# Two unread fp32 products in each of the first four steps of an attention loop

## The chip, the cores and the metric

The kernel runs on one Trainium2 chip, on all eight of its cores. Each core computes one batch element, with the same program and the same weights; the cores exchange nothing. The time of a run is the device time of the slowest core, in microseconds, and runs are compared by their medians. A core has five engines with a queue of instructions each: TensorE (PE) multiplies matrices into PSUM, VectorE (DVE), ScalarE (ACT) and GpSimd (POOL) work on elements, and SyncE (SP) issues transfers. They wait for one another by semaphores only.

## The reference

For x of 8 x 1024 x 256 (fp32) it computes one layer of attention and one linear layer, each behind a normalisation and with a residual:

```
x = x + attention(layernorm(x))
x = x + (layernorm(x) @ CB.T) * (SCB / 127) + bias
```

The attention has 16 heads of 16 channels and three branches over the same queries (q and k turned by rotary factors): a window of 64 positions, compressed keys and values (64 blocks of 16 positions, weighted sums), and 16 selected positions (the first 8 of the two blocks with the highest mean score). Each branch has a masked softmax of its own. The three results are mixed by gates, softmax(x @ Wg + bg), and multiplied by Wo.

## The kernel before

A core holds 1024 rows, as 8 tiles of 128. Three stages follow one another. The first (projections) normalises, computes q and k in fp32 and turns them into stacks of f16 parts. The second (selection) computes values and gates, picks blocks, and begins with the scores of the first tiles. The third is the loop `attention()`, which takes 17 steps, k = 0 to 16. A step handles 8 of the 16 heads (4 pairs) of one tile: two steps make a tile.

The order of TensorE's work is written by hand, and the engine takes it strictly in that order. In step k it does: the columns of scores against compressed and selected keys (`cs_columns(k)`, L637 and L639), the products of probabilities and values of the step before (`weigh_values(k - 1)`, L662 for the window and L668 to L670 for the rest), the first part of an output (`output_first(k)`: two fp32 transposes, L681, from step 4 on), a transpose of row maxima (`turn_maxima(k + 2)`, L603), row scores of the window for step k + 7 (`row_window`, L484 and L488), the second part of the output (`output_second(k)`: two fp32 products of 256 columns, four records in the trace, L695 in even steps and L705 in odd ones, from step 4 on), the window's columns for the next step (`window_columns(k + 1)`, L616 and L620, or L625 for the first tile) and row scores of compressed keys (`row_cs(k + 3)`, L508 and L510). Nearly all of these are f16 or bf16; those of L662 have 16 or 17 columns, those of L616 64, L484 128.

The other engines follow. ACT takes two exponentials of the window's scores (L863, L864), copies the transposed maxima (L745) and takes two exponentials for the rest (L872, L873). DVE reduces maxima (L1121, L1130, L1131), computes the low half of the window's probabilities (win_lo, L1137), for which `window_columns` of the next step waits since it writes the same PSUM banks, divides and weights (L1143 to L1153), and from step 5 on adds residuals (L1161) and finishes results (L1171). POOL splits maxima (L1285 to L1290), computes the low half of the other probabilities (cs_lo, L1297), which the L668 to L670 of the next step read, and sums branches (L1306, L1308).

PSUM has eight banks. MISC_BANK, the last, takes the output's transposes and products, and before the loop the product of the mean of the ffn weights (L598, fp32, 256 columns, same form as L695).

Of the kernel before, what the change touches and what calls it, by code (L numbers as in the profile page):

```python
# [14 lines left out]
P = 128  # L15
S, D = 1024, 256
# [3 lines left out]
DC = D // P  # L20
# [103 lines left out]
def build(nc, x, xt_d, w_in_d, w_out_d, rows_d, cols_d, pe_d, consts, out):  # L124
    with ExitStack() as ctx:
        def sb(name, shape, dt=F32):
            return ctx.enter_context(nc.sbuf_tensor(name, shape, dt))
# [33 lines left out]
        w_out = sb("w_out", [P, DC, 2 * D])  # L161
# [24 lines left out]
        x_t = sb("x_t", [P, DC, S])  # L186
# [56 lines left out]
        ps = ctx.enter_context(nc.psum_tensor("ps", [P, 8, 512], F32))  # L243

        CK_BANK, CV_BANK, QT_BANK, KT_BANK, MEAN_BANK, SMALL_BANK = 2, 3, 4, 5, 6, 7
        ROW_BANK, CCOL_BANK, WCOL_BANK, OUT_BANK, MISC_BANK = 0, 3, 4, 6, 7
# [122 lines left out]
        def _(pe):  # L369
# [101 lines left out]
            def row_window(i):  # L471
                t = i // 2
                if i == 0:
                    pe.wait_ge(s_late, 16 * LATE)
                    pe.wait_ge(s_qst, T)
                    pe.wait_ge(s_kst, T)
                else:
                    pe.wait_ge(s_rwm, i)
                s = row_window_banks(i)
                for j, pair in pairs_of(i):  # L480
                    for b in range(2):
                        for g in range(2):
                            at = t * P + g * WIN
                            pe.matmul(s[g * WIN:(g + 1) * WIN, b, j * P:(j + 1) * P], q_stack[head_rows(b, KR), pair, at:at + WIN],  # L484
                                      k_stack[head_rows(b, KR), pair, at:at + P], start=j == 0, stop=False, skip_group_check=True)
                if t:
                    for b in range(2):
                        last = pe.matmul(s[:, b].rearrange("p (h k) -> p h k", h=G), queries[head_rows(b, WIN), :],  # L488
                                         band[head_rows(b, WIN), 1:2, :].broadcast_to([WIN, G, P]), start=False, stop=True, skip_group_check=True)
                else:  # L490
                    for g in range(2):
                        for b in range(2):
                            last = pe.matmul(s[g * WIN:(g + 1) * WIN, b].rearrange("p (h k) -> p h k", h=G), queries[head_rows(b, WIN), 0:WIN],
                                             band[head_rows(b, WIN), g:g + 1, :].broadcast_to([WIN, G, P]), start=False, stop=True, skip_group_check=True)
                last.then_inc(s_rw, 1)
# [105 lines left out]
            def turn_maxima(i):  # L601
                pe.wait_ge(s_negp, i + 1)
                pe.transpose(halves_of(slice(0, 48), ROW_BANK, P), neg_parts[:, i % 2].rearrange("p b r a h -> p (b r a h)"), ident_h).then_inc(s_mt_ps, 1)  # L603

            def window_columns(i):
                t = i // 2
                pe.wait_ge(s_mrow[i % 2], 32 * (i // 2 + 1))
                if i:
                    pe.wait_ge(s_lw, i)
                else:  # L610
                    pe.wait_ge(s_rwm, W_EARLY)
                for j, pair in pairs_of(i):
                    for g in range(2):
                        for b in range(2):
                            at = t * P + g * WIN
                            pe.matmul(ps[:, WCOL_BANK + b, j * P + g * WIN:j * P + (g + 1) * WIN], k_stack[head_rows(b, KM), pair, at:at + P],  # L616
                                      q_stack[head_rows(b, KM), pair, at:at + WIN], start=j == 0 and g == 0, stop=False, skip_group_check=True)
                if t:
                    for b in range(2):
                        last = pe.matmul(ps[:, WCOL_BANK + b, :].rearrange("p (h q) -> p h q", h=G), band[head_rows(b, WIN), 1, :],  # L620
                                         queries[head_rows(b, WIN), :].unsqueeze(1).broadcast_to([WIN, G, P]), start=False, stop=True, skip_group_check=True)
                else:
                    for g in range(2):
                        for b in range(2):
                            last = pe.matmul(ps[:, WCOL_BANK + b, :].rearrange("p (h q) -> p h q", h=G)[:, :, g * WIN:(g + 1) * WIN], band[head_rows(b, WIN), g, :],  # L625
                                             queries[head_rows(b, WIN), 0:WIN].unsqueeze(1).broadcast_to([WIN, G, WIN]), start=False, stop=True, skip_group_check=True)
                last.then_inc(s_wcol, 1)

            def cs_columns(i):
                t = i // 2  # L630
                bank = CCOL_BANK
                if i == 0:
                    pe.wait_ge(s_csv, 5)
                else:
                    pe.wait_ge(s_pc, i)
                for j, pair in pairs_of(i):
                    pe.matmul(ps[:, bank, j * P:(j + 1) * P], cs_stack[:, pair].rearrange("p b n -> p (b n)"),  # L637
                              q_stack[:, pair, tile_cols(t)], start=j == 0, stop=False, skip_group_check=True)
                last = pe.matmul(ps[:, bank, :].rearrange("p (h q) -> p h q", h=G), which_pair[:, t, :],  # L639
                                 mask_rows[:, tile_cols(t)].unsqueeze(1).broadcast_to([MR, G, P]), start=False, stop=True, skip_group_check=True)  # L640
                if i >= XG:
                    for j, pair in pairs_of(i):
                        pe.matmul(ps[j * 2 * XB:(j + 1) * 2 * XB, CCOL_BANK - 1, 3 * P:], cs_stack_x[:, pair].rearrange("p b n -> p (b n)"),
                                  q_stack[:, pair, tile_cols(t)], start=True, stop=False, skip_group_check=True)
                    last = pe.matmul(ps[:, CCOL_BANK - 1, 3 * P:], which_x[:, t - FIRST_X, :], mask_rows[:, tile_cols(t)], start=False, stop=True, skip_group_check=True)
                last.then_inc(s_ccol, 1)
# [61 lines left out]
            def output_first(k):  # L708
                t, late = divmod(k - 4, 2)
                if 0 <= t < T:  # L710
                    (turn_x1 if late else turn_attn)(t)

            def output_second(k):
                t, late = divmod(k - 4, 2)
                if 0 <= t < T:
                    (feed_forward if late else project_out)(t)

            def attention():
                for k in range(GROUPS + 1):
                    if k < GROUPS:  # L720
                        cs_columns(k)
                    if k:
                        weigh_values(k - 1)
                    output_first(k)
                    if k + 2 < GROUPS:
                        turn_maxima(k + 2)
                    if k + W_EARLY < GROUPS:
                        row_window(k + W_EARLY)
                    output_second(k)
                    if k + 1 < GROUPS:  # L730
                        window_columns(k + 1)
                    if k + AHEAD < GROUPS:
                        row_cs(k + AHEAD)

            projections()
            selection()
            attention()
            for k in range(GROUPS + 1, GROUPS + 4):
                output_first(k)
# [657 lines left out]
```

## Time and profile before

| | us |
|---|---|
| median of 3 runs | 205.69 (204.64 to 206.57) |
| profiled execution | 203.34 |
| its span, slowest core (core 2) | 201.6 |
| spans of the eight cores | 196.6 to 201.6 |
| PE busy, share of the span | 161.6, 80% |
| DVE / ACT / POOL busy | 125.6 / 104.0 / 100.2 |
| mean granted TensorE clock, cores 2 to 7 | 0.84 to 0.85 |

The profile is of one execution. The span runs from the first instruction to the last on a core. The granted clock is the share of TensorE's full clock: 1.00 stands for 2.4 GHz, 0.50 for 1.2 GHz, and a value between the two is a mean over a stretch with both. Matmuls are pipelined, so their busy times overlap one another, and the length of a piece of work is best taken from start to start. Each fp32 product of 256 columns shows as two records. A row of a view by windows names the stretch in us from the span's start, its length, then the busy time and number of instructions of PE, PE's weight loads, DVE, ACT and POOL in this order, and last the granted clock, the DMA share and GB/s.

### The profile page before, as it was taken

Reading aid. Unit: us, or ns where it says so; the run is one execution under the profiler, and the core shown is the slowest. Engines: PE = TensorE matmul, PEld = TensorE weight load, DVE = VectorE, ACT = ScalarE, POOL = GpSimd, SP = SyncE. Lnnn points to the kernel's source line nnn. Section 1 sums busy time; section 2 is a strip of 40 time slices with the busy share of each in tenths; the row PEclk is TensorE's granted clock in tenths of the full one; section 3 lists DMA queues with packets and bytes.
Section 4 is the critical chain, followed back from the end, with each engine's and each line's share of the span. In section 5 each row is a group of like instructions: output and inputs, shape, how many; then the busy total and the mean of one; then the engine's idle time right before and its main releaser. Section 6 shows DMA issues by size and latency. Waiting matters only on the chain.

```text
span 201.6 us, 5417 instructions; the slowest of 8 cores (196.6 to 201.6 us)
## 1 busy us (share of the span) xinstructions
PE 161.6 (80%) x2210; PEld 101.7 (50%) x2210; DVE 125.6 (62%) x289; ACT 104.0 (52%) x165; POOL 100.2 (50%) x186
## 2 busy tenths in 40 slices
PE   2385766398578994948899999999999999997764
PEld 1132433254356672523556665666666666665332
DVE  0198848548732853474667664989997887564230
ACT  2011635437654463116675545777888887881000
POOL 8649583714310226111534452857576868585302
PEclk9999999979999999695555555999999999996555
DMA  5898000000001204000000000000001010100000
GB/s 83 246 346 212 6 0 3 2 0 0 0 2 45 53 5 109 1 2 6 2 6 6 3 5 6 2 6 4 32 6 32 5 30 6 59 3 26 0 26 26
DMA packets 7766, 7.12 MB, mean 35 GB/s; under 512 B 3077, under 2 KB 6613, under 8 KB 7742
## 3 DMA queue, kind: packets, MB, share of 16 engines
q1 hardware_dynamic: 7742, 6.78, 12.8%
q8 instruction: 17, 0.28, 0.6%
q14 instruction: 7, 0.06, 0.1%
HBM read 4.49 MB, written 1.05 MB: 27 GB/s over the span
## 4 chain that ended last, share of the span: by engine, by line
PE 41%; POOL 6%; issue 3%; ACT 2%; DVE 2%; POOLq 0%; DVEq 0%
PE ps L662 6%; PE ps L695 5%; PE ps L705 4%; PE ps L616 3%; PE ps L681 2%; PE ps L637 2%; PE ps L639 2%; POOL cs_lo L1297 2%; PE ps L484 2%; PE ps L668 2%; PE ps L508 2%; PE ps L620 2%; PE ps L488 2%; PE ps L510 2%; PE ps L669 1%
## 5 line engine op out<-in xcount | busy, mean ns | idle before, releaser
L1297 POOL TENSOR_TENSOR cs_lo<-probs,cs_hi 128x512 f16<-128x512 f32 (+1 forms) x16 | 19.5, 1216 | 22.9 <-ACT probs L873 22.8
L1137 DVE TENSOR_TENSOR win_lo<-ps,win_hi 128x1024 f16<-128x1024 f32 x16 | 19.6, 1224 | 11.9 <-ACT ps L864 11.9
L863 ACT ACTIVATE win_hi<-ps,p_bias,score_scale 128x1024 f16<-128x1024 f32 x16 | 19.3, 1204 | 10.0 <-PE ps L620 7.0
L1121 DVE TENSOR_REDUCE neg_max<-ps 128x8 f32<-128x1024 f32 x16 | 19.5, 1220 | 5.4 <-PE ps L488 4.1
L388 PE MATMUL ps<-w_in,x_t 128*128 128x512 f32 x32 | 18.2, 699 | 3.4 <-DMA w_in<-in_w_in 3.4
L864 ACT ACTIVATE ps<-ps,p_bias,score_scale 128x1024 f32<-128x1024 f32 x16 | 18.7, 1170 | 0.0
L1248 POOL TENSOR_TENSOR rope_s<-qk,tables 128x256 f32<-128x256 f32 x16 | 13.0, 836 | 9.4 <-ACT qk L748 9.4
L748 ACT ACTIVATE qk<-ps,rstd 128x512 f32<-128x512 f32 x8 | 5.5, 688 | 23.0 <-PE ps L388 23.0
L662 PEld LDWEIGHTS ps<-v_half,win_hi 128*64 128x64 f16 x256 | 14.8, 123 | 4.5 <-issue 3.3
L662 PE MATMUL ps<-v_half,win_hi 128*64 128x17 f16 (+1 forms) x256 | 16.4, 185 | 0.5 <-DVE weighted L1153 0.5
L662 PE MATMUL ps<-v_pair,win_hi 128*64 128x17 f16 (+1 forms) x256 | 16.4, 185 | 0.0
L662 PE MATMUL ps<-v_pair,win_lo 128*64 128x17 f16 x128 | 15.4, 183 | 0.0
L662 PE MATMUL ps<-v_half,win_lo 128*64 128x17 f16 x128 | 15.4, 183 | 0.0
L1253 POOL TENSOR_TENSOR v_pair<-values,v_pair 128x256 f16<-128x256 f32 x8 | 5.4, 670 | 19.4 <-ACT gate L748 19.4
L662 PEld LDWEIGHTS ps<-v_pair,win_hi 128*64 128x64 f16 x256 | 14.9, 123 | 0.0
L1285 POOL TENSOR_SCALAR neg_lim<-neg_max 128x24 f32<-128x24 f32 x16 | 4.7, 294 | 20.2 <-issue 9.6
L662 PEld LDWEIGHTS ps<-v_pair,win_lo 128*64 128x64 f16 x128 | 14.4, 124 | 0.0
L662 PEld LDWEIGHTS ps<-v_half,win_lo 128*64 128x64 f16 x128 | 14.4, 124 | 0.0
L695 PE MATMUL ps<-w_out,attn_t 128*128 128x256 f32 x32 | 11.9, 506 | 2.0 <-ACT attn_t L745 2.0
L705 PE MATMUL ps<-w_out,x_t 128*128 128x256 f32 x32 | 10.9, 472 | 2.3 <-ACT x_t L745 2.3
L873 ACT ACTIVATE probs<-ps,p_bias,score_scale 128x512 f32<-128x512 f32 (+1 forms) x16 | 12.8, 798 | 0.0
L872 ACT ACTIVATE cs_hi<-ps,p_bias,score_scale 128x512 f16<-128x512 f32 (+1 forms) x16 | 12.7, 793 | 0.0
(214 smaller groups left out, 454.6 us busy)
## 6 DMA issues: line engine op xcount, KB each, us to landing
x_t<-in_xt SPq DMA_DIRECT2D x4, 256.0 KB, 6.8
x_in<-in_x SPq DMA_DIRECT2D x4, 256.0 KB, 7.6
out<-values SPq DMA_DIRECT2D x8, 128.0 KB, 1.8
v_half<-v_pair SPq DMA_DIRECT2D x7, 136.0 KB, 2.4
w_in<-in_w_in SPq DMA_DIRECT2D x2, 385.5 KB, 6.8
w_out<-in_w_out SPq DMA_DIRECT2D x1, 512.0 KB
q_stack<-max_rows SPq DMA_DIRECT2D x32, 6.0 KB
rows_all<-in_rows SPq DMA_DIRECT2D x1, 385.5 KB
```

What stands on the lines that cost most here:

```text
L388: last = pe.matmul(ps[:, t % 2, :], x_t[:, c, tile_cols(t)], w_in[:, c, 0:2 * D], start=c == 0, stop=c == DC - 1)
L662: pe.matmul(heads[g * WIN:(g + 1) * WIN, 2 * j + b, 0:width], p[:, s, b, at], v[:, t, h, part], start=j == 0 and b == 0 and n == 0, stop=F ...
L695: last = pe.matmul(ps[:, MISC_BANK, 0:D], attn_t[:, t % 2, c, :], w_out[:, c, 0:D], start=c == 0, stop=c == DC - 1)
L705: last = pe.matmul(ps[:, MISC_BANK, 0:D], x1_t[:, t % 2, c, :], w_out[:, c, D:], start=c == 0, stop=c == DC - 1)
L863: act.activation(win_hi[:, i % 3], scores, ACT.Exp, bias=p_bias[:], scale=score_scale[:])
L864: act.activation(scores, scores, ACT.Exp, bias=p_bias[:], scale=score_scale[:]).then_inc(s_pw, 1)
L872: act.activation(cs_hi[:, i % 3, at], scores, ACT.Exp, bias=p_bias[:], scale=score_scale[:])
L873: act.activation(probs[:, i % 2, at], scores, ACT.Exp, bias=p_bias[:], scale=score_scale[:]).then_inc(s_pc, 1)
L1121: dve.tensor_reduce(neg_max[:, i, 0], row_window_banks(i).rearrange("p b (h k) -> p b h k", h=G), AX.X, ALU.max, negate=True).then_inc(s_r ...
L1137: dve.tensor_tensor(win_lo[:, i % 3], ps[:, WCOL_BANK:WCOL_BANK + 2, :], win_hi[:, i % 3], ALU.subtract).then_inc(s_lw, 1)
L1248: last = pool.tensor_tensor(by_head(rope_s[:, t % 2], 2 * H)[:, :, e::2], by_head(qk[:, t % 2], 2 * H)[:, :, 1 - e::2], s, ALU.mult)
L1297: pool.tensor_tensor(cs_lo[:, i % 3, at], probs[:, i % 2, at], cs_hi[:, i % 3, at], ALU.subtract).then_inc(s_lc, 1)
```

## The change

A function `keep_clock()` is added to TensorE's program and called in steps 0 to 3 of the loop, behind `output_first(k)`, which does nothing in these steps, and ahead of `turn_maxima(k + 2)`. It multiplies the first 128 columns of x_t (the transposed and centred input, both halves) with the output weights, fp32, 256 columns, into MISC_BANK. Nothing reads the product: the first output transpose of step 4 overwrites it. It has no wait and no semaphore.

```diff
--- before.py
+++ after.py
@@ -715,6 +715,11 @@
                 if 0 <= t < T:
                     (feed_forward if late else project_out)(t)
 
+            def keep_clock():
+
+                for c in range(DC):
+                    pe.matmul(ps[:, MISC_BANK, 0:D], x_t[:, c, 0:P], w_out[:, c, 0:D], start=c == 0, stop=c == DC - 1)
+
             def attention():
                 for k in range(GROUPS + 1):
                     if k < GROUPS:
@@ -722,6 +727,8 @@
                     if k:
                         weigh_values(k - 1)
                     output_first(k)
+                    if k < 4:
+                        keep_clock()
                     if k + 2 < GROUPS:
                         turn_maxima(k + 2)
                     if k + W_EARLY < GROUPS:
```

On TensorE, at step 0 (ps is PSUM; x_t, w_out, neg_parts the tiles read), the order of instructions differs so:

```order
@@ -94,4 +94,5 @@
 L637 MATMUL ps<-q_stack,cs_stack 128x128 x4
 L639 MATMUL ps<-cs_masks 128x512
+L721 MATMUL ps<-w_out,x_t 128x256 x2
 L603 MATMUL ps<-halves,neg_parts 48x128
 L484 MATMUL ps<-k_stack,q_stack 64x128 x16
```

The two products stand between the last of the columns of scores and the transpose of maxima; all else is in its place.

In step 1, and in the same way in steps 2 and 3, the place is behind the products of probabilities and values:

```order
@@ -163,4 +164,5 @@
 L669 MATMUL ps<-cs_parts,cs_hi 128x2x34
 L670 MATMUL ps<-cs_parts,cs_lo 128x2x34
+L721 MATMUL ps<-w_out,x_t 128x256 x2
 L603 MATMUL ps<-halves,neg_parts 48x128
 L484 MATMUL ps<-k_stack,q_stack 64x128 x16
```

The two products come ahead of the same L603 again. On the other engines no instruction is added, taken away or moved.

## Rows read from the trace of the kernel before

**Rows 1.** the cores, spans and mean granted clock
```profile
core 0: 196.6 us, clock 0.887
...
core 2: 201.6 us, clock 0.853
```

**Rows 2.** the page's slices: PE busy and granted clock, in tenths
```profile
PE   2385766398578994948899999999999999997764
...
PEclk9999999979999999695555555999999999996555
```

**Rows 3.** windows, core 2: length, busy us (instructions), clock, DMA share, GB/s
```profile
98.10:104.33 6.23, 6.23 (x109) 4.05 (x108) 4.16 (x8) 3.98 (x6) 2.36 (x5) 0.50 0.02 5
...
110.55:116.89 6.34, 6.34 (x109) 4.08 (x108) 4.23 (x8) 3.99 (x6) 3.56 (x8) 0.50 0.02 3
...
130.89:136.18 5.29, 5.29 (x114) 3.47 (x114) 4.76 (x10) 4.14 (x7) 3.04 (x7) 1.00 0.02 5
```

**Rows 4.** timeline, PE, step 0: start, us, line, names [idle before <-releaser]
```profile
92.69 0.61 PE L637 MATMUL ps<-q_stack,cs_stack 128*128 128x128 f16 x4
...
93.77 0.30 PE L603 MATMUL ps<-halves,neg_parts 128*48 128x128 f16 x1
...
96.48 0.61 PE L616 MATMUL ps<-q_stack,k_stack 54*128 54x64 f16 x16 [1.30 <-DVE win_lo L1137]
```

**Rows 5.** timeline, PE, core 2, step 4 and the start of step 5
```profile
121.97 2.07 PE L695 MATMUL ps<-w_out,attn_t 128*128 128x256 f32 x4
123.98 0.61 PE L616 MATMUL ps<-q_stack,k_stack 54*128 54x64 f16 x16
...
125.59 0.40 PE L637 MATMUL ps<-q_stack,cs_stack 128*128 128x128 f16 x4
```

**Rows 6.** windows, core 2, before and at the rise of the clock
```profile
98.00:120.00 22.00, 22.00 (x387) 14.63 (x387) 14.46 (x27) 13.46 (x17) 10.38 (x23) 0.50 0.02 4
...
123.00:126.00 3.00, 3.00 (x31) 1.51 (x29) 0.61 (x2) 0.94 (x1) 0.84 (x1) 0.63 0.04 8
```

**Rows 7.** timeline, PE of core 1, the output product of step 4
```profile
125.24 2.07 PE L695 MATMUL ps<-w_out,attn_t 128*128 128x256 f32 x4
```

**Rows 8.** windows, core 1, at the rise of its clock
```profile
126.00:129.00 3.00, 3.00 (x32) 1.53 (x30) 0.80 (x2) 0.76 (x1) 1.10 (x1) 0.67 0.04 8
```

**Rows 9.** timeline, PE, core 2, the fp32 products ahead of the loop
```profile
80.42 1.70 PE L598 MATMUL ps<-w_out,over_d 128*128 128x256 f32 x4 [2.69 <-POOL w_out L1275]
...
82.48 1.22 PE L448 MATMUL ps<-values,block_wx 128*128 128x256 f32 x2
```

**Rows 10.** windows, core 2, after these products
```profile
85.00:90.00 5.00, 2.69 (x54) 1.33 (x48) 3.48 (x7) 1.24 (x4) 0.40 (x2) 1.00 0.01 2
```

**Rows 11.** chain of waits, core 2, step 6: start, us, engine, line
```profile
132.95 0.25 PE ps L681 x2
...
134.04 1.06 PE ps L695 x4
...
135.66 0.30 PE ps L508 x4
135.96 0.29 PE ps L510
```

**Rows 12.** timeline, core 2: L603, cs_lo and the L668 behind it
```profile
133.13 0.24 PE L603 MATMUL ps<-halves,neg_parts 128*48 128x128 f16 x1
...
135.19 1.15 POOL L1297 TENSOR_TENSOR cs_lo<-probs,cs_hi 128x512 f16<-128x512 f32 x1 [1.30 <-ACT probs L873]
...
137.69 0.21 PE L668 MATMUL ps<-cs_parts,cs_hi 128*128 128x68 f16 x1
```

**Rows 13.** windows, core 2 (first two) and core 0: the loop and the tail
```profile
126.00:182.00 56.00, 52.99 (x1161) 35.78 (x1163) 46.58 (x107) 45.22 (x64) 39.93 (x78) 1.00 0.06 17
183.00:201.00 18.00, 12.00 (x39) 6.83 (x39) 4.57 (x14) 1.54 (x4) 4.53 (x9) 0.51 0.06 22
...
183.00:196.00 13.00, 6.78 (x39) 4.05 (x39) 4.57 (x14) 1.53 (x4) 4.53 (x9) 1.00 0.09 30
```

## The prediction

> **What bounds the kernel now.** I read the cores first [rows 1]: all eight run the same program, end within 5 us of each other, and the slowest, core 2, has a span of 201.6 us; its execution took 203.34 us, so 1.7 us lie around the span. The median of the timed runs is 205.69 us, 2.35 us above that execution. I sum on the profiled one and move the result to the median, because what differs between executions is not shown by one trace.
>
> Next the page's slices [rows 2]. PE is at 9 tenths nearly everywhere from the 20th slice on, but the clock row under it has a hole: 5 tenths from about 90 to 125 us, then full. So TensorE, busy all the time, runs at 1.2 GHz there instead of 2.4. The windows of the loop [rows 3] put numbers on it: in steps 1 and 3 PE is busy 6.23 of 6.23 and 6.34 of 6.34 us at a granted clock of 0.50, DVE only 4.2 us and ACT 4.0 us; in step 6 PE is busy 5.29 of 5.29 us at 1.00. Nobody is waited for in any of these, PE's own speed sets the step. These windows are cut where the first L637 of a step starts, so their bounds are the starts of the steps; with the one of step 0 at 92.69 [rows 4] and of step 5 at 125.59 [rows 5] the lengths are: step 0 5.41 us (92.69 to 98.10), step 1 6.23, step 2 6.22 (104.33 to 110.55), step 3 6.34, step 4 8.70 (116.89 to 125.59), together 32.90 us. Step 6, at full clock and with output work in it, is 5.29 us [rows 3].
>
> What did PE do before the clock rose? In step 4 it ran, for the first time in the loop, two fp32 transposes and the output product of 256 columns: L695, four records, 121.97 to 123.98 by the start of the next line [rows 5]. The clock of the stretch from 123 to 126 us is 0.63 on average [rows 6], so 0.78 of its 3 us are at full clock and it rose at about 125.2, 3.2 us after the product began. On core 1, which is 3.3 us behind, L695 starts at 125.24 and the stretch from 126 to 129 has 0.67, so the clock rose at 128.0, 2.8 us after [rows 7, 8]. A like place stands at 80 us: L598, the same shape, runs from 80.42, an fp32 product of L448 follows at 82.48, and over 85 to 90 the clock is 1.00 although PE is busy only 2.69 of 5 us [rows 9, 10]; the page's slices show it at 6 tenths just before [rows 2]. Against that, 22 us of PE at 22.00 busy with f16 products of 16 to 128 columns, most of them on half the array, never lifted it [rows 6].
>
> **The change, part by part.** It adds two fp32 matrix products (four records) of exactly L695's shape, in steps 0 to 3, between the weighing of values and L603. It removes and moves nothing, sets no semaphore and waits on none; its inputs were loaded long before. No DMA is added. It writes the bank that the output products use from step 4 on, so nothing else is touched before that.
>
> Direct price: four records of that shape cost 2.01 us at half clock (121.97 to 123.98) [rows 5] and 1.06 us at full clock [rows 11]. In step 0 there is cover: PE sits idle 1.30 us ahead of L616, for DVE's win_lo [rows 4], and the pair lies before that idle time, so 0.71 us of it show there. In steps 1 to 3 PE has no idle time at half clock [rows 3], so all of it shows. Were this all, the price is 0.71 + 3 x 2.01 = 6.7 us slower.
>
> What it may buy: the clock. The pair of step 0 starts at 93.77, where L603 stands now [rows 4]. If it works like L695 did, the clock is up about 3.2 us later, near 97.0, and at the latest in the first part of step 1. Then
> - step 0, left at half clock throughout: 5.41 + 2.01 - 1.30 = 6.12 us;
> - steps 1 to 3 at full clock: like step 6, 5.29 us, without its transposes L681 (0.25), and with narrower L508 and L510 (80 columns a product instead of 112, of 0.30 + 0.29 us, at most 0.17) [rows 11]: 4.87 to 5.04, I take 4.95, so 14.85 us;
> - step 4: 5.29 us.
>
> Sum 26.26 us against 32.90: 6.6 us less. From the profiled execution that is 196.7, from the median 205.69 it is **199.1 us**. If step 0's last 1.8 us already run at full clock, half of its PE part goes too, at most 0.9 us more.
>
> Does another engine take over at full clock? DVE is busy 4.2 us in such a step without output work and ACT 4.0 [rows 3], both under 4.95. The closest chain is the one that the pair is put in front of: L603, ACT's copy of maxima, two exponentials, POOL's cs_lo, then L668 of the next step. In step 6 L603 starts at 133.13, cs_lo starts at 135.19 and takes 1.15, so it ends at 136.34, and L668 starts at 137.69: 1.35 us of slack [rows 12]. Now the pair stands ahead of L603 rather than behind it, which takes 1.06 of it; about 0.3 us is left. If cs_lo were late by 0.3 us in each of three steps, 0.9 us are lost. At half clock the same distance is longer.
>
> The Trainium skill, "TensorE: Matmul & The Clock Gate", Part 1, says that the throttled clock is the default and that activity of the array releases it, and its list of advice asks simply for a TensorE that is kept busy. Read as busy time, that speaks against this change, as PE is busy already and stays throttled here; the trace does not agree with that reading, 22.00 of 22.00 us busy at 0.50 [rows 6]. By it the result would be the 6.7 us loss. Part 4 of the same page says that transposes do not count as busy in the same way; by that, L681 was no part of what lifted the clock in step 4, and the pair alone should do.
>
> **Rivals.**
> - *Later rise.* The pair of step 0 stands in thinner surroundings than L695 (idle before 96.48, L637 just begun), and the slowest core decides. If one core's clock rises only after step 1's pair, step 1 costs 6.23 + 2.01 = 8.24 instead of 4.95: 3.3 us of the gain go, 202.4 us. If only after step 2's, another 3.3: 205.7, no change. For it: the L695 rise needed both records before it and after it in the stream; against: both cores shown rose within one step of L695 [rows 6, 7, 8], and the place at 80 us is as thin as step 0 [rows 9].
> - *The pair does not lift the clock* (the other side: slower). It takes the transposes of step 4 as well, or only the heavier mix there. The clock then rises in step 4 as before, and all is price: 205.69 + 6.7 = 212.4 us. This decides as soon as steps 0 to 3 stay at half clock on one core. Against: L598 is followed by a rise without a transpose ahead of it, but with L448's products behind it.
> - *The clock rises and falls again* between pairs. At full clock a step is 4.95 us with one pair in it, as steps 5 to 15 have, and there the clock stays at 1.00 for 56 us [rows 13]. Price some 3 us of the gain, little chance.
> - *The tail.* Core 2 runs 183 to 201 at 0.51, core 0 has 1.00 in the same work and ends 5.0 us earlier [rows 1, 13]. Where the fall comes seems to hang on small shifts. If the shift of 6.6 us happened to spare all cores: 194 us. It cannot get worse, the slowest has it already.
>
> **How the numbers follow.** Rise after step 0's pair on all cores, 199.1: 0.47. After step 1's on the slowest, 202.4: 0.24. Rise with a tail spared as well, 194 to 197: 0.07. Rise with part of it lost again or after step 2's, 203 to 206: 0.09. No rise, 212.4: 0.13. The likeliest case's own range is 197.5 to 200.8 (0.9 either way from its bounds, and some 0.7 for the median). The range for 8 in 10 reaches from the likeliest down to 196.5 and over the later rise up to 204.5; it leaves out the spared tail and the loss. One per cent, 2.06 us, is about what such a measurement tells from no change: faster than 203.6 takes the first three cases and a little of the fourth, 0.80; within, 0.07; slower, 0.13.
>
> **What would show it.** In the changed kernel the granted clock of steps 1 to 3 is 1.00 instead of 0.50, steps 1 to 3 take about 4.95 us by L637, step 0 about 6.1, step 4 5.3 instead of 8.7; the four new records take 2.0 us in step 0 and 1.06 later; L616 of step 0 has no idle time ahead. If the clock row shows 0.50 up to 125 us and later, the prediction is wrong in its main step; if steps are at 1.00 but take over 5.3 us, then PE waits ahead of L668 for POOL's cs_lo, and the cover was mis-sized.

## The result and the profile after

The changed kernel takes 197.32 us (median of 4 runs, 196.09 to 204.17) beside 205.29 us for the kernel before: a ratio of 0.962, 95% interval 0.951 to 0.973, so about 8 us faster. The profiled execution takes 196.72 us, 6.6 us less than the one before (203.34). In one execution of the four a single core ended 7.5 us behind the next; the ratios, here and below, are of executions in the faster of two states, which leaves this one out, while the medians are of all.

The page's slices, with the rows that answer to [rows 2]: busy tenths of PE and the granted clock.

```profile
PE   1575796398866999475999999999999999978674
...
PEclk9999589969999999788599999999999999996555
```

The hole in the clock row is nearly gone. Before, seven slices in a row stood at 5; now one does in that place, and from the 21st on the row is full up to the tail. The cores [rows 1]:

```profile
core 0: 194.9 us, clock 0.900
...
core 2: 189.0 us, clock 0.943
```

The slowest core is core 0 now, at 194.9 us. Windows of core 0, cut at the first L637 of steps 0, 1, 4 and 5, and the tail, answer to [rows 3] and to the second row of [rows 13]; columns as there.

```profile
93.52:98.86 5.34, 5.34 (x55) 2.93 (x54) 2.02 (x2) 4.19 (x6) 0.75 (x4) 0.59 0.01 3
98.86:103.73 4.87, 4.79 (x112) 3.26 (x112) 3.61 (x9) 3.61 (x6) 2.33 (x5) 1.00 0.02 5
...
113.47:118.97 5.50, 5.32 (x114) 3.47 (x114) 4.68 (x9) 4.51 (x7) 3.81 (x7) 1.00 0.04 9
118.97:124.26 5.29, 5.29 (x115) 3.47 (x114) 5.08 (x13) 4.19 (x7) 4.27 (x10) 1.00 0.01 2
...
176.40:194.90 18.50, 12.00 (x39) 6.83 (x39) 4.57 (x14) 1.53 (x4) 4.52 (x9) 0.50 0.06 21
```

Step 0 takes 5.34 us at a mean clock of 0.59, step 1 4.87 us at 1.00 (steps 2 and 3 as well), step 4 5.50 us and step 5 5.29 us, both at 1.00. The tail from 176.4 on still runs at 0.50. On TensorE's timeline of step 0, core 0, the place that answers to [rows 4] reads:

```profile
94.60 2.07 PE L721 MATMUL ps<-w_out,x_t 128*128 128x256 f32 x4
96.60 0.30 PE L603 MATMUL ps<-halves,neg_parts 128*48 128x128 f16 x1
...
97.81 0.46 PE L616 MATMUL ps<-q_stack,k_stack 54*128 54x64 f16 x16
```

The pair, four records of L721, takes 2.00 us from 94.60 to the next start at 96.60, and L616 has no idle time ahead of it any more, where 1.30 us stood before. The clock of step 0, 0.59 over 5.34 us, means 0.96 us at full clock at its end: it rose at 97.9, 3.3 us after the pair began. On all eight cores of this profile it was up before step 1 began; step 0 takes 5.34 us on core 0 and 5.42 to 5.77 us on the others.

Where did the time come from? On core 2 before, steps 0 to 4 took 32.90 us; on core 0 after, they take 118.97 - 93.52 = 25.45 us. That is 7.45 less. Core 0 enters the loop 0.8 us later than core 2 did, and behind step 5's start it takes 75.9 us to the end, as before (76.0). 7.45 - 0.8 is the 6.6 us between the two profiles.

### The profile page after: what moved, and what is told of

Read it like the earlier page. It is cut to its first block, busy times and chain, and to the rows that moved or that the text cites. A ratio compares the mean times of both kernels' runs of the same rounds, so it can differ in the third digit from the quotient of the medians.

```text
span 194.9 us, 5449 instructions; the slowest of 8 cores (189.0 to 194.9 us)
## 1 busy us (share of the span) xinstructions
PE 157.7 (81%) x2226; PEld 100.2 (51%) x2226; DVE 124.7 (64%) x289; ACT 103.6 (53%) x165; POOL 99.9 (51%) x186
## 4 chain that ended last, share of the span: by engine, by line
PE 35%; POOL 6%; ACT 4%; issue 4%; DVE 3%; POOLq 0%; DVEq 0%; ACTq 0%
PE ps L695 5%; PE ps L662 4%; PE ps L705 4%; PE ps L681 2%; POOL cs_lo L1304 2%; PE ps L637 2%; PE ps L721 2%; PE ps L616 2%; PE ps L639 2%; PE ps L668 1%; PE ps L484 1%; PE ps L508 1%; PE ps L488 1%; PE ps L510 1%; PE ps L620 1%
## 5 line engine op out<-in xcount | busy, mean ns | idle before, releaser
L1144 DVE TENSOR_TENSOR win_lo<-ps,win_hi 128x1024 f16<-128x1024 f32 x16 | 19.6, 1224 | 11.5 <-ACT ps L871 11.5
L388 PE MATMUL ps<-w_in,x_t 128*128 128x512 f32 x32 | 19.8, 751 | 2.3 <-DMA w_in<-in_w_in 2.3
L662 PE MATMUL ps<-v_half,win_hi 128*64 128x17 f16 (+1 forms) x256 | 14.3, 178 | 0.5 <-DVE weighted L1160 0.5
L662 PEld LDWEIGHTS ps<-v_half,win_hi 128*64 128x64 f16 x256 | 12.8, 112 | 3.7 <-issue 2.5
L662 PE MATMUL ps<-v_pair,win_hi 128*64 128x17 f16 (+1 forms) x256 | 14.3, 178 | 0.0
L662 PE MATMUL ps<-v_half,win_lo 128*64 128x17 f16 x128 | 13.5, 177 | 0.0
L662 PE MATMUL ps<-v_pair,win_lo 128*64 128x17 f16 x128 | 13.5, 177 | 0.0
L662 PEld LDWEIGHTS ps<-v_pair,win_hi 128*64 128x64 f16 x256 | 12.8, 112 | 0.0
L695 PE MATMUL ps<-w_out,attn_t 128*128 128x256 f32 x32 | 10.9, 472 | 2.0 <-ACT attn_t L752 2.0
L388 PEld LDWEIGHTS ps<-w_in,x_t 128*128 128x128 f32 x32 | 7.7, 244 | 9.4 <-issue 8.8
L662 PEld LDWEIGHTS ps<-v_half,win_lo 128*64 128x64 f16 x128 | 12.5, 113 | 0.0
```

The costliest lines, as they stand in the source:

```text
L388: last = pe.matmul(ps[:, t % 2, :], x_t[:, c, tile_cols(t)], w_in[:, c, 0:2 * D], start=c == 0, stop=c == DC - 1)
L662: pe.matmul(heads[g * WIN:(g + 1) * WIN, 2 * j + b, 0:width], p[:, s, b, at], v[:, t, h, part], start=j == 0 and b == 0 and n == 0, stop=F ...
L695: last = pe.matmul(ps[:, MISC_BANK, 0:D], attn_t[:, t % 2, c, :], w_out[:, c, 0:D], start=c == 0, stop=c == DC - 1)
L1144: dve.tensor_tensor(win_lo[:, i % 3], ps[:, WCOL_BANK:WCOL_BANK + 2, :], win_hi[:, i % 3], ALU.subtract).then_inc(s_lw, 1)
```

## The experiments

Each was run beside the kernel before on the same chip. My theory: what lifts the clock is the amount of work that the array does, and the pair adds enough of it. The chief rivals: it is busy time, or fp32 as such; the gain needs the pairs of steps 1 to 3, or doesn't.

**Only step 0's pair.**

```diff
-                    if k < 4:
+                    if k < 1:
                         keep_clock()
```

> Pair only in step 0, none in steps 1 to 3. My theory (array activity lifts the clock, and the loop's own products at full clock are enough to hold it): the clock is up from the end of step 0, steps 1 to 3 shrink from 4.87 to about 4.4 us, since the 1.06 us of the pair go and the round of window scores, exponentials and win_lo (0.7 + 2.3 + 1.2 us) becomes the bound; about 1.3 us faster than the changed kernel's 197.3, so 196. Rival (the pairs of steps 1 to 3 hold the clock): it falls again in step 1 or 2, those steps go back to 6.2 us at 0.50 until step 4; 200 to 204 us.

Measured: 203.89 us (median of 5, 200.95 to 210.55), the kernel before beside it 203.61 (203.36 to 204.00). In the medians no gain is left (the lowest of the five lies 2.7 us under the kernel before). The windows say why: core 3 over steps 1 to 3, core 7 over the same, core 1 over step 1 and then over most of steps 2 and 3.

```profile
100.00:118.40 18.40, 18.40 (x322) 12.12 (x321) 12.62 (x24) 11.46 (x16) 8.57 (x19) 0.50 0.02 5
...
96.70:110.20 13.50, 11.87 (x322) 7.99 (x321) 10.72 (x24) 11.35 (x16) 8.23 (x19) 1.00 0.03 6
...
96.50:100.90 4.40, 3.95 (x108) 2.66 (x107) 3.15 (x9) 3.94 (x6) 2.80 (x6) 1.00 0.03 7
103.00:112.50 9.50, 9.16 (x155) 5.65 (x152) 7.51 (x14) 5.81 (x9) 5.36 (x12) 0.50 0.02 6
```

Core 3's clock was not lifted by the single pair and stayed at 0.50 until 118 us; core 4, the slowest of this profile (202.1 us), stayed there into step 4. Cores 6 and 7 were lifted and kept it, with steps 1 to 3 of 4.3 to 4.7 us, shorter than with the pairs, as expected. Core 1 was lifted, ran step 1 in 4.40 us and fell to 0.50 again; cores 0, 2 and 5 were lifted and fell again in step 3 or 4, and step 4 takes 7.2 to 8.9 us there. So both theories hold a part: the loop's own work holds the clock on some cores and not on others, and one pair is not certain to lift it. The pairs of steps 1 to 3 are a second chance and a hold, not mere cost. The slowest core decides, so the sure thing wins over the faster step.

**No pair in step 0.**

```diff
-                    if k < 4:
+                    if 0 < k < 4:
                         keep_clock()
```

> Pairs in steps 1 to 3, none in step 0. My theory: step 0 is as in the kernel before, 5.41 us, step 1 stays at 0.50 up to its pair and takes 7.5 to 8.2 us, then the clock is up; against the changed kernel step 0 saves 0.2 and step 1 costs 2.6 to 3.3, so about 200 us, still some 5 us under the kernel before. Rival (step 0 is special, for instance because its pair fills idle time ahead of win_lo): no rise before step 4, 211 us.

Measured: 198.83 us (198.31 to 204.77), 4.8 us under the 203.61 beside it. Windows of core 0, steps 0, 1, and 2 with 3:

```profile
92.80:98.30 5.50, 4.20 (x52) 2.04 (x51) 2.36 (x2) 4.38 (x6) 1.71 (x4) 0.50 0.02 4
98.30:105.80 7.50, 7.50 (x113) 5.00 (x113) 3.90 (x8) 3.67 (x6) 1.83 (x5) 0.56 0.01 3
105.80:115.50 9.70, 9.61 (x223) 6.53 (x222) 7.29 (x17) 7.27 (x11) 5.81 (x13) 1.00 0.01 4
```

Step 0 is the old 5.4 us at 0.50; step 1 takes 7.5 us and its mean clock of 0.56 shows the rise at its very end; then 1.00. The rise moved with the pair by one step, on all eight cores of the profile. Step 0's place is not special.

**The same pairs on a quarter of the rows.**

```diff
-                    pe.matmul(ps[:, MISC_BANK, 0:D], x_t[:, c, 0:P], w_out[:, c, 0:D], start=c == 0, stop=c == DC - 1)
+                    pe.matmul(ps[:, MISC_BANK, 0:D], x_t[0:32, c, 0:P], w_out[0:32, c, 0:D], start=c == 0, stop=c == DC - 1)
```

> The same pairs in the same places, but each product contracts over 32 rows of the array instead of 128: as many instructions, columns and as much time, a quarter of the array at work. My theory (what lifts the clock is how much of the array works, not how long PE is busy): no rise before step 4, each pair is pure price of 0.7 to 2.0 us, 211 to 212 us, slower than the kernel before by about 6.7. Rival (busy time or fp32 as such lifts it): same as the changed kernel, 197 us.

Measured: 210.65 us (209.43 to 212.13), a ratio of 1.036 (1.027 to 1.045): 7.0 us slower than the kernel before. The timeline of core 2 has the pair in step 0, with 32 rows of the array:

```profile
94.63 1.91 PE L721 MATMUL ps<-w_out,x_t 32*128 32x256 f32 x4
96.47 0.30 PE L603 MATMUL ps<-halves,neg_parts 128*48 128x128 f16 x1
```

It takes 1.84 us, nearly as long as the full pair (2.00). The windows of the same core, step 0 and then steps 1 to 3:

```profile
93.70:99.30 5.60, 5.60 (x55) 3.30 (x53) 2.45 (x2) 4.39 (x6) 1.31 (x4) 0.50 0.02 3
99.30:124.00 24.70, 24.70 (x334) 15.66 (x333) 12.62 (x24) 11.75 (x16) 8.88 (x19) 0.50 0.02 4
```

PE is busy 24.70 of 24.70 us, with four records more in each step, fp32, of 256 columns, and the clock is 0.50 throughout; steps 1 to 3 take 8.22, 8.23 and 8.33 us. In this place neither busy time nor the number of instructions nor fp32 as such lifts the clock, while the same products on all 128 rows do. This is also the price of the change where it fails: 0.22 us in step 0 (5.63 instead of 5.41) and 2.0 us in each of three steps, with pairs of 1.84 us in place of 2.00, are 6.2 of the 7.0 us, where the rival on the slow side had 6.7.

**f16 in place of fp32.**

```diff
-                for c in range(DC):
-                    pe.matmul(ps[:, MISC_BANK, 0:D], x_t[:, c, 0:P], w_out[:, c, 0:D], start=c == 0, stop=c == DC - 1)
+                for c in range(4):
+                    pe.matmul(ps[:, MISC_BANK, :], nat_k[:, 0, 0:2, :].rearrange("p h r -> p (h r)"), nat_k[:, 0, 0:8, :].rearrange("p h r -> p (h r)"), start=c == 0, stop=c == 3)
```

> In place of each fp32 pair four f16 products of 512 columns on the full array (unread, same bank). An fp32 product of 256 columns took as long as 1024 columns of f16, so the array work is alike, 1.7 us at half clock and 0.85 at full. My theory (array work counts, fp32 has nothing special): clock up after step 0 as in the changed kernel, 197 us, within 1 us. Rival (it is the fp32 products): no rise before step 4, 210 us.

Measured: 200.10 us (197.74 to 202.66), 3.5 us under the 203.61 beside it, two of the four executions at 198. Core 5, step 0 and then steps 1 to 3:

```profile
91.80:97.10 5.30, 5.30 (x56) 2.35 (x55) 2.13 (x2) 4.21 (x6) 0.89 (x4) 0.58 0.02 3
97.10:111.50 14.40, 14.20 (x335) 8.95 (x335) 11.22 (x25) 11.15 (x16) 8.45 (x19) 1.00 0.02 5
```

The clock rises at the end of step 0 as with fp32, on seven of eight cores in the profile (the eighth in step 1), and steps 1 to 3 take 4.79 us. So it need not be fp32. The median is 3 us above what I expected.

**One product instead of two.**

```diff
-                for c in range(DC):
-                    pe.matmul(ps[:, MISC_BANK, 0:D], x_t[:, c, 0:P], w_out[:, c, 0:D], start=c == 0, stop=c == DC - 1)
+                for c in range(1):
+                    pe.matmul(ps[:, MISC_BANK, 0:D], x_t[:, c, 0:P], w_out[:, c, 0:D], start=c == 0, stop=c == 0)
```

> One fp32 product instead of two in each of steps 0 to 3 (two records, 1.0 us at half clock, 0.5 at full). My theory (the pair lifts the clock by its amount of array work): half the dose fails on most cores in step 0 and lifts the clock on some in step 1 or 2; slowest core 203 to 208 us. Rival (any dense fp32 product at that place does it): clock up after step 0 everywhere, steps 1 to 3 near 4.4 us, 195.5 us, faster than the changed kernel.

Measured: 208.73 us (199.66 to 210.17); the kernel before beside it 203.73. Core 4 over steps 1 to 3, and core 2 over step 1 and over steps 2 and 3:

```profile
102.80:124.60 21.80, 21.80 (x328) 13.53 (x327) 12.62 (x24) 11.82 (x16) 8.64 (x19) 0.50 0.02 4
...
98.10:104.80 6.70, 6.70 (x110) 4.37 (x109) 3.88 (x8) 3.72 (x6) 1.81 (x6) 0.56 0.02 3
104.80:113.90 9.10, 9.02 (x220) 5.86 (x220) 7.10 (x16) 7.41 (x11) 5.86 (x14) 1.00 0.02 4
```

No core was lifted in step 0. Core 2 was lifted at the end of step 1 by the second product, core 4 only near the end of step 4, and it ends last (206.0 us in the profile). With half the amount, three of the four executions take 207.8 us or more, longer than the kernel before; the fourth takes 199.66.

**Fills ahead of the loop.** `fill(n, columns, bank)`, used in the kernels from here on, issues n unread f16 products of so many columns on the full array, with the operands of the f16 run above.

```diff
                 turn_maxima(0)
+                fill(4, 512, MISC_BANK)
                 row_window(5)
                 row_cs(1)
+                fill(3, 512, MISC_BANK)
                 row_window(6)
```

> The changed kernel plus unread f16 products of 512 columns in PE's idle time ahead of the loop: four ahead of row_window(5) (0.85 us of the 1.44 idle), three ahead of row_window(6) (0.64 of 0.94). My theory (the clock falls near 90 us because the array does little between 86 and 90): it stays at 1.00 through step 0, which goes from 5.4 to 5.7 down to about 5.0, and the last 2 to 3 us ahead of the loop run at full clock: 1.5 to 2 us faster than the changed kernel, 195.5. Rival (waits on other engines set that stretch whatever the clock): clock up, but under 0.5 us gained.

Measured: 199.76 us (196.95 to 204.64), a ratio of 0.975 (0.959 to 0.992): not better than the changed kernel's 0.962, and above the 195.5 us expected. Core 0, from ahead of the loop to the end of step 0, and then most of step 1; and below it the row of L622 (the line of L616 in this kernel) from its timeline:

```profile
86.00:96.00 10.00, 7.65 (x125) 3.96 (x123) 5.98 (x12) 4.28 (x7) 2.18 (x7) 1.00 0.02 5
96.20:102.80 6.60, 6.60 (x102) 4.55 (x104) 3.04 (x8) 3.07 (x5) 1.66 (x5) 0.50 0.01 2
```

```profile
95.11 0.41 PE L622 MATMUL ps<-q_stack,k_stack 54*128 54x64 f16 x16 [1.18 <-DVE win_lo L1150]
```

The clock stays at 1.00 past 90 us and step 0 takes 4.78 us, as my theory had it, but then it falls, near 96 us on core 0, and step 1 takes 7.6 us on six of eight cores. At full clock the pair is over sooner and PE is idle 1.18 us ahead of window_columns. The fall was put off, not removed. That the idle time brings it on is argued from this row; the held version below bears on it.

**Late fills.** The changed kernel, and from step 10 on:

```diff
+                    if k >= 10:
+                        fill(1, 512, ROW_BANK + 1)
                     output_second(k)
...
+                    if k >= GROUPS - 1:
+                        fill(2, 512, ROW_BANK + 1)
...
                 output_first(k)
+                fill(2, 512, ROW_BANK + 1)
                 output_second(k)
+                fill(2, 512, ROW_BANK + 1)
```

> The changed kernel plus unread f16 products of 512 columns from step 10 on: one ahead of the output products of each step (0.21 us, into 0.31 us of idle time), two behind each output stage from step 15 on, and two in each wait of the tail. My theory (the falls near 151, 158 and 175 to 182 us come from too little array work there): the clock stays at 1.00 to the end on all cores, steps 11 and 12 take 5.0 and 5.3 on all, and from L637 of step 15 to the end it is 19.6 to 20.3 us instead of up to 24.5: slowest core 190, 192 us. Rival (the tail is bound by its waits, the fills only add work): within 1 us of 197.

Measured: 200.52 us (194.06 to 205.37), where 192 was expected; the median tells little, as in two of the four executions one or two cores end past 202 us, and the other two are at 196.01 and 194.06. The profile tells more. From the first L637 of step 15 to the end, the changed kernel on core 0:

```profile
170.40:194.90 24.50, 16.86 (x168) 10.42 (x166) 8.30 (x24) 5.74 (x9) 9.78 (x15) 0.62 0.05 17
```

And this one on core 1 over the same work, and on core 0 from step 1 up to 0.8 us before its end:

```profile
174.60:194.20 19.60, 15.51 (x186) 9.21 (x184) 8.27 (x24) 5.74 (x9) 9.74 (x15) 1.00 0.06 22
...
98.60:189.00 90.40, 86.09 (x1720) 56.27 (x1719) 67.83 (x154) 62.98 (x89) 57.82 (x111) 1.00 0.05 16
```

The tail takes 19.60 us at 1.00, where the changed kernel takes 24.50 at 0.62; it is 19.6 to 19.8 on every core. The falls near 151 and 158 us, which cost cores 4 and 6 of the changed kernel 1.5 us in each of steps 11 and 12, are gone too. The profiled execution gains only 0.7 us all the same: on its slowest core, core 1, the clock rose in step 1 and not in step 0, and these two steps took 5.93 and 6.92 us.

**Small fills everywhere, no pairs.** Fills ahead of the loop and late as above, and in steps 0 to 3 in place of the pair:

```diff
+                    if k < 4:
+                        fill(2, 512, MISC_BANK)
                     if k + 1 < GROUPS:
                         window_columns(k + 1)
```

> Both sets of fills, and in steps 0 to 3 two f16 products of 512 columns ahead of window_columns, where PE waits for win_lo at full clock, in place of the fp32 pair. My theory: the clock is at 1.00 from 84 us to the end, step 0 4.4 to 4.8, steps 1 to 3 4.4 to 4.7 instead of 4.87: another 1 to 2 us on top of both gains, 188 to 190 us. Rival (0.43 us of fill is too little to hold the clock in steps 1 to 3): it falls there on some cores, 194 to 200.

Measured: 206.94 us (200.21 to 212.12), slower than the changed kernel and far above the 188 to 190 expected; the profiled execution is the one at 200.21. Core 0 from 1 us into step 0 up to the end of step 4, and later:

```profile
91.50:125.00 33.50, 33.10 (x463) 18.65 (x463) 19.28 (x34) 18.70 (x26) 12.74 (x26) 0.50 0.02 4
130.00:190.00 60.00, 57.85 (x1167) 37.79 (x1166) 46.63 (x107) 43.33 (x61) 41.55 (x78) 1.00 0.06 18
```

The clock fell near 91 us, and half the pair's columns did not lift it again before step 4 on cores 0 and 2; the others were lifted in step 1 or 2. So the fill was too little, as the rival had it, though the rival too had named less time (194 to 200). The fill also stands in another place than the pair, ahead of window_columns, so this run alone does not show that the amount is the cause.

**The changed kernel again, held, and with step 0's pair doubled.** The first is the measure for the other two.

> The changed kernel once more, unaltered, with more repetitions, as the measure for the two beside it. My theory: median 197 to 198 us, and in some executions one core is lifted only after step 1's pair or later and ends 3 to 9 us behind its neighbours, so single executions lie at 200 to 205. Rival (the pair lifts every core in step 0 always): all executions within 1 us of 197.

Measured: 199.34 us (195.86 to 205.24, 7 runs) beside 205.26 for the kernel before; ratio 0.961 (0.949 to 0.972), the same as at first. In three of the seven, one core ends at 203.3 or 203.4 us, 6 to 8 us behind the next. In the profile, cores 0 and 2 were lifted only in step 1 and end at 194.9 and 197.2 us, core 2 last of all. Core 0, steps 0 and 1:

```profile
94.30:100.30 6.00, 6.00 (x56) 3.21 (x55) 2.45 (x2) 4.44 (x6) 1.41 (x4) 0.50 0.02 3
100.30:107.30 7.00, 6.92 (x113) 4.68 (x113) 3.93 (x8) 3.38 (x6) 1.71 (x5) 0.65 0.01 2
```

The held version has the pairs, both sets of fills, two more products behind row_window(6), and in step 0 four ahead of window_columns:

```diff
                 row_window(6)
+                fill(2, 512, MISC_BANK)
...
+                    if k == 0:
+                        fill(4, 512, MISC_BANK)
                     if k + 1 < GROUPS:
                         window_columns(k + 1)
```

> The changed kernel with its pairs, the fills ahead of the loop (two more behind row_window(6)), four f16 products of 512 columns in step 0 ahead of window_columns, where PE idled 1.18 us for win_lo at full clock and the clock fell near 96, and the late fills from step 10 on. My theory: the clock stays at 1.00 from about 85 us to the end on nearly all cores; step 0 4.8 us, steps 1 to 3 4.87, last L637 to the end 19.6: cores 187 to 191, 190 to 192 us. Rival (the fall near 96 us has another cause than that idle time): step 1 takes 7.6 us on several cores again, 195 us.

Measured: 193.67 us (190.64 to 209.74, 6 runs), ratio to the kernel before 0.938 (0.928 to 0.948), against 0.961 for the changed kernel beside it. The windows of core 2: ahead of the loop, step 0, steps 1 to 14, from step 15 to the end; then core 0 in step 9.

```profile
86.00:91.80 5.80, 5.16 (x76) 2.19 (x74) 3.67 (x11) 1.19 (x4) 0.73 (x3) 1.00 0.01 2
91.80:96.60 4.80, 4.60 (x61) 2.39 (x57) 2.43 (x3) 4.08 (x6) 1.51 (x4) 1.00 0.03 8
96.60:168.10 71.50, 70.55 (x1536) 47.02 (x1535) 59.19 (x131) 57.11 (x80) 47.45 (x96) 1.00 0.05 15
168.10:187.80 19.70, 15.58 (x186) 9.26 (x184) 8.35 (x24) 5.74 (x9) 9.83 (x15) 1.00 0.07 22
...
140.30:146.90 6.60, 6.29 (x110) 3.93 (x110) 4.45 (x12) 4.54 (x7) 4.78 (x10) 0.74 0.08 25
```

The clock is at 1.00 from 86 us to the end on core 2, step 0 takes 4.78 us and no core falls near 96. Three cores fell once, in step 9, which has neither row scores of the window nor a fill, and lost 1.5 us there. This beats both kernels, though the median is above the 190 to 192 us expected. The four products in step 0 and the two behind row_window(6) were not tried apart, so that the idle time of step 0 is the cause of the fall near 96 us is likely, not shown.

The doubled pair in step 0:

```diff
                     if k < 4:
                         keep_clock()
+                    if k == 0:
+                        keep_clock()
```

> The changed kernel with the pair twice in step 0. My theory (array work lifts the clock; one pair is near the least that does, so a core now and then misses it): step 0 7.0 to 7.7 us, but no core stays at 0.50 beyond it, and the executions at 200 us and over vanish; median 198 to 199. Rival (the missed cores have another cause): as often 203 to 206 us as the changed kernel beside it.

Measured: 198.34 us (196.72 to 203.81, 6 runs), ratio 0.963 (0.953 to 0.974). Core 0, step 0 and then steps 1 to 3:

```profile
95.60:102.00 6.40, 6.27 (x59) 3.99 (x58) 2.20 (x2) 3.93 (x6) 0.55 (x3) 0.68 0.01 1
102.00:116.60 14.60, 14.40 (x333) 9.85 (x333) 11.17 (x25) 11.24 (x16) 8.76 (x18) 1.00 0.02 5
```

In the profile every core is lifted in step 0, which takes 6.4 to 6.8 us. But two of six executions still have one core at 202 us, where the expectation had such executions vanish. So the theory stands for what the profile shows; what kept the late cores back no trace shows.

## Why the prediction was right, and where it missed

- *The clock is the bound of steps 0 to 4, and array work lifts it.* Shown, by the profile and from both sides: f16 products of about equal amount do it, a quarter of the rows at nearly equal time does not. The Trainium skill, "TensorE: Matmul & The Clock Gate", Part 1, says that the clock is set by how busy TensorE has been. Read as busy time, that had spoken against the change; the quarter-row run, 24.70 of 24.70 us busy at 0.50, does not agree with this reading. The same page of the Trainium skill, Part 4, says that transposes do not count as busy in the same way; the pair lifted the clock without the L681 of step 4, which fits, but no run here tests a transpose alone.
- *The pair's price*: 2.01 us at half clock and 1.06 at full were forecast; 2.00 was measured (94.60 to 96.60), and 1.04 in step 2 (105.63 to 106.67, below). The 1.30 us of idle time did cover part of it in step 0.
- *The rise 3.2 us after the pair's start*: 3.3 us on core 0, 3.5 to 4.4 on the others. The sum took step 0 as all at half clock, 6.12 us, with up to 0.9 less named beside it. That term of the sum was mis-sized: it is 5.34 us on core 0.
- *Steps 1 to 3*: 4.95 forecast, 4.87 measured. *Step 4*: 5.29 forecast, 5.50 measured; L603 waits 0.18 us there for POOL, on the timeline of core 0:

```profile
115.96 0.24 PE L603 MATMUL ps<-halves,neg_parts 128*48 128x128 f16 x1 [0.18 <-POOL neg_parts L1297]
```

- *What bounds a step at full clock*: here the prediction named the wrong wait. It watched cs_lo and L668. The timeline of step 2 on core 0, all engines, shows that the chain bites ahead of that, at the next step's L637:

```profile
105.63 1.11 PE L721 MATMUL ps<-w_out,x_t 128*128 128x256 f32 x4
...
106.67 0.24 PE L603 MATMUL ps<-halves,neg_parts 128*48 128x128 f16 x1
...
107.11 0.76 ACT L879 ACTIVATE cs_hi<-ps,p_bias,score_scale 128x512 f16<-128x512 f32 x1
...
107.78 0.76 ACT L880 ACTIVATE probs<-ps,p_bias,score_scale 128x512 f32<-128x512 f32 x1
...
108.59 0.23 PEld L637 LDWEIGHTS ps<-q_stack,cs_stack 128*128 128x128 f16 x4 [0.30 <-ACT probs L880]
...
108.62 1.15 POOL L1304 TENSOR_TENSOR cs_lo<-probs,cs_hi 128x512 f16<-128x512 f32 x1 [1.74 <-ACT probs L880]
```

The pair (105.63) puts off L603 (106.67), so ACT's second exponential ends at 108.54, and the weights of the next L637 wait for it 0.30 us; PE's matmuls are busy 4.79 of 4.87 us. POOL's cs_lo starts right after and is in time. So it is another wait for the same exponential, PE's own at L637 and ahead of L668, that bites, at a cost of 0.1 us a step.

The parts of the sum: 25.45 us measured against 26.26, of which step 0 is 0.8. The rest between 199.1 and 197.32 lies in the step from the profiled execution to the medians, which the prediction could not see. From profile to profile the gain is 6.6 us, just as summed, and that is luck: the steps gained 7.45 us, 0.8 more than summed, and core 0 entered the loop 0.8 us later than core 2 had. In the medians the gain is 8.0 us the first time and 5.9 the second; 197.32 lies just under the likeliest case's own range (197.5 to 200.8), the repetition's 199.34 inside it.

- *Later rise*, given 0.24, is real: cores 0 and 2 of the repetition show it, and so does the run without later pairs. Its 3.3 us were somewhat too much: with steps 0 and 1 at 5.94 and 7.00 us, such a core is 2.7 us behind one with 5.34 and 4.87. The run's time hides it in part, as cores enter the loop 4 us apart.
- *The tail* was not spared: core 0 is at 0.50 through all of it. What it is worth, 5 us, is shown by the late fills.

**Open.** In 4 of the 11 executions of the changed kernel (1 of 4, then 3 of 7) one core ends at 202.4 to 203.4 us, 6 to 8 us behind the next, and the execution takes 204.2 to 205.2 us. That is no gain: the kernel before took 203.4 to 206.6 us beside them, but for one execution at 225.3. None of the four was profiled. In each, the late core also has the lowest mean clock, 0.855 to 0.857, which makes 58 to 59 us of its span at 0.50, where core 0 of the profiled execution (194.9 us, 0.900) has 39. A step with its pair takes 8.23 us at 0.50 (quarter-row run) and 4.87 at 1.00, so 20 us more at 0.50 cost an estimated 8 us. The loss therefore goes with the clock, and would fit a rise that comes later than step 1; in which steps the clock was down is not shown. Whether values matter, zeros in place of x, was not tried.

## What to carry to other kernels

Where PE is busy without a gap and the granted clock is at half, look at what the array does rather than how long it is busy: narrow or half-array products can leave the clock down, and a few full-array products, unread, in a wait or even on the path, can more than pay for themselves. Dose them so that the worst core is lifted, repeat them until the kernel's own work carries the clock, and look for the places at full clock after which it falls again. Look at every execution and not only at the profiled one: here about one in three still had a core that gained nothing. Test the place with a product of the same length on a quarter of the rows: if that loses and the full one wins, as here, it is the clock.

## What the runs showed that I had not expected

A step without its pair is shorter (4.4 us against 4.87) and the kernel is slower all the same: of the eight cores of that profile, two are not lifted before the end of step 3 and four fall to 0.50 again. Holding the clock up for one step longer (fills ahead of the loop) can cost more than it gives: step 0 fell to 4.78 us and step 1 rose to 7.6. And the last 24.5 us shrank to 19.6 by products that nothing reads.
